# Nine token normalisations with the variance taken per token on the partitions, table loads moved, weight split moved to GpSimd

### What does this kernel compute?

```python
def _layernorm(x, axis=-1, eps=1e-05):
    m = jnp.mean(x, axis=axis, keepdims=True)
    v = jnp.var(x, axis=axis, keepdims=True)
    return (x - m) / jnp.sqrt(v + eps)
...
h = h + _L0_attn_ref(_layernorm(h), ...)   # linear attention
h = h + _L0_ffn_ref(_layernorm(h), ...)    # switch experts (f0)
h = h + _L1_attn_ref(_layernorm(h), ...)   # row attention (a1)
h = h + _L1_ffn_ref(_layernorm(h), ...)    # top-2 experts (f1)
h = h + _L2_attn_ref(_layernorm(h), ...)   # scan attention (a2)
h = h + _L2_ffn_ref(_layernorm(h), ...)    # three-layer experts (f2)
h = h + _L3_attn_ref(_layernorm(h), ...)   # Mamba (a3), with two layer norms inside
h = h + _L3_ffn_ref(_layernorm(h), ...)    # top-2 experts (f3)
```

### Which lines change?

Nine of the ten norms (all but that of linear attention, which keeps the old form as `wide_norm_*`) now use the chunk's squares as the stationary operand: three small matmuls per chunk give the variance as a 114x2 tile, tokens on the partitions and one column per sequence. Ln and Exp work on 114x6 per chunk. The result is spread back over the features by six matmuls per chunk, each with one column of it broadcast to 64 columns as weights and a 114x114 identity as the moving operand, into the banks that held the variance before. VectorE copies the centred chunks from PSUM to SBUF, since the product now reads the spread values from PSUM. The filler matmul in the norm goes. TensorE's order is variance 0, 1, spread 0, variance 2, spread 1, 2. The table for Ln and Exp is loaded at the end of the stages that used another one, and in the first stage. In `experts2` the split of the weights runs on GpSimd in two halves.

```diff
--- before.py
+++ after.py
@@ -29,6 +29,7 @@
 NV, NN = 64, 16
 CAPACITY = 321
 EPS = 1e-5
+VAR = 400
 LAST = NTOK - (NCH - 1) * CH
 MAIN = NTOK - 1
 BLOCKS = [(0, 9), (9, 16)]
@@ -104,6 +105,8 @@
 
         self.ln_centred, self.ln_square, self.ln_var = self.sem("ln_centred"), self.sem("ln_square"), self.sem("ln_var")
         self.ln_log, self.ln_rstd, self.ln_out = self.sem("ln_log"), self.sem("ln_rstd"), self.sem("ln_out")
+        self.ln_exp, self.ln_copied = self.sem("ln_exp"), self.sem("ln_copied")
+        self.tok_log, self.tok_rs = sb("tok_log", [TT, 2 * NT]), sb("tok_rs", [TT, 2 * NT])
         self.norms = 0
         self.stage_sems, self.cleared = [], []
 
@@ -154,11 +157,9 @@
 
 
 
-def norm_tensor(chip, k, src, ready=None):
+def wide_norm_tensor(chip, k, src):
     nc, pe = chip.nc, chip.nc.tensor
     for c in range(NCH):
-        if ready is not None:
-            pe.wait_ge(ready, c + 1)
         nc.tensor.matmul(chip.pa[:, c, 0:CH], chip.w("centre"), chunk(src, c),
                          start=True, stop=True).then_inc(chip.ln_centred, 1)
     for c in range(NCH):
@@ -168,12 +169,60 @@
     keep_clock(chip, chip.psum[:, 7], 1)
 
 
-def norm_vector(chip, k, out, then=None):
+def norm_tensor(chip, k, src, ready=None):
+
+
+
+    nc, pe = chip.nc, chip.nc.tensor
+    for c in range(NCH):
+        if ready is not None:
+            pe.wait_ge(ready, c + 1)
+        nc.tensor.matmul(chip.pa[:, c, 0:CH], chip.w("centre"), chunk(src, c),
+                         start=True, stop=True).then_inc(chip.ln_centred, 1)
+
+    def variance(c):
+        pe.wait_ge(chip.ln_square, NCH * k + c + 1)
+        for j in range(3):
+            last = nc.tensor.matmul(chip.pb[0:TT, c, VAR + 2 * j:VAR + 2 * j + 2], chip.sq[:, TT * (3 * c + j):TT * (3 * c + j + 1)],
+                                    chip.w("mean")[:, 0:128:64], start=True, stop=True)
+        last.then_inc(chip.ln_var, 1)
+
+    def spread(c):
+        pe.wait_ge(chip.ln_exp, NCH * (k - 1) + c + 1)
+        for j in range(3):
+            for b in range(NB):
+                at = 2 * (3 * c + j) + b
+                last = nc.tensor.matmul(chip.pb[64 * b:64 * b + 64, c, TT * j:TT * j + TT],
+                                        chip.tok_rs[:, at:at + 1].to_broadcast([TT, 64]), chip.w("ident", rows=TT, cols=TT),
+                                        start=True, stop=True, skip_group_check=True)
+        last.then_inc(chip.ln_rstd, 1)
+
+    variance(0)
+    variance(1)
+    spread(0)
+    variance(2)
+    spread(1)
+    spread(2)
+
+
+def wide_norm_vector(chip, k, out):
     nc, v = chip.nc, chip.nc.vector
     for c in range(NCH):
         v.wait_ge(chip.ln_rstd, NCH * k + c + 1)
         nc.vector.tensor_tensor(chunk(out, c), chip.pa[:, c, 0:CH], chunk(chip.rs, c),
                                 ALU.mult).then_inc(chip.ln_out, 1)
+
+
+def norm_vector(chip, k, out, then=None):
+    nc, v = chip.nc, chip.nc.vector
+    for c in range(NCH):
+        v.wait_ge(chip.ln_square, NCH * k + c + 1)
+        nc.vector.tensor_copy(chunk(chip.rs, c), chip.pa[:, c, 0:CH]).then_inc(chip.ln_copied, 1)
+    for c in range(NCH):
+        v.wait_ge(chip.ln_copied, NCH * (k - 1) + c + 1)
+        v.wait_ge(chip.ln_rstd, NCH * k + c + 1)
+        nc.vector.tensor_tensor(chunk(out, c), chip.pb[:, c, 0:CH], chunk(chip.rs, c),
+                                ALU.mult).then_inc(chip.ln_out, 1)
         if then is not None:
             then(c)
 
@@ -196,23 +245,47 @@
         act_func_set_id=table_set, name=nc.get_next_instruction_name(), engine=mybir.EngineType.Activation))
 
 
-def norm_scalar(chip, k, twice=False, loaded=False):
+def wide_norm_scalar(chip, k):
 
 
     nc, a = chip.nc, chip.nc.scalar
-    eps = chip.w("eps", first=1 if twice else 0, cols=1)
-    if not loaded:
-        load_functions(nc, EXP_LN)
+    eps = chip.w("eps", cols=1)
     for c in range(NCH):
         a.wait_ge(chip.ln_centred, NCH * k + c + 1)
         nc.scalar.activation(chunk(chip.sq, c), chip.pa[:, c, 0:CH], ACT.Square).then_inc(chip.ln_square, 1)
     for c in range(NCH):
         a.wait_ge(chip.ln_var, NCH * k + c + 1)
         nc.scalar.activation(chunk(chip.sq, c), chip.pb[:, c, 0:CH], ACT.Ln, bias=eps,
-                             scale=1.0 + EPS if twice else 1.0).then_inc(chip.ln_log, 1)
+                             scale=1.0).then_inc(chip.ln_log, 1)
         a.wait_ge(chip.ln_log, NCH * k + c + 1)
         nc.scalar.activation(chunk(chip.rs, c), chunk(chip.sq, c), ACT.Exp,
                              scale=-0.5).then_inc(chip.ln_rstd, 1)
+
+
+
+
+def norm_scalar(chip, k, twice=False):
+
+
+    nc, a = chip.nc, chip.nc.scalar
+    eps = chip.w("eps", rows=TT, first=1 if twice else 0, cols=1)
+
+    def square(c):
+        a.wait_ge(chip.ln_centred, NCH * k + c + 1)
+        nc.scalar.activation(chunk(chip.sq, c), chip.pa[:, c, 0:CH], ACT.Square).then_inc(chip.ln_square, 1)
+
+    def rstd(c):
+        of = slice(6 * c, 6 * c + 6)
+        a.wait_ge(chip.ln_var, NCH * k + c + 1)
+        nc.scalar.activation(chip.tok_log[:, of], chip.pb[0:TT, c, VAR:VAR + 6], ACT.Ln, bias=eps,
+                             scale=1.0 + EPS if twice else 1.0).then_inc(chip.ln_log, 1)
+        a.wait_ge(chip.ln_log, NCH * k + c + 1)
+        nc.scalar.activation(chip.tok_rs[:, of], chip.tok_log[:, of], ACT.Exp, scale=-0.5).then_inc(chip.ln_exp, 1)
+
+    for c in range(NCH):
+        square(c)
+    for c in range(NCH):
+        rstd(c)
 
 
 
@@ -270,6 +343,7 @@
                 act.dma_start(dft[32 * g:32 * g + 18, :], small[0:18, at:at + 16]).then_inc(s_dft, 16)
             act.dma_start(xe[:, :, :], xedge).then_inc(s_e, 16)
             act.dma_start(chip.h[:, 0:1], cls2).then_inc(s_cls, 16)
+            load_functions(nc, EXP_LN)
             act.wait_ge(s_wp, 1)
             for half in range(2):
                 patch_weights(nc.scalar.copy, half, 0).then_inc(s_wl, 1)
@@ -344,7 +418,7 @@
 
         @block.tensor
         def _(pe):
-            norm_tensor(chip, k_ln, chip.h)
+            wide_norm_tensor(chip, k_ln, chip.h)
             chip.need(pe, 1)
             for c in range(NCH):
                 pe.wait_ge(chip.ln_out, NCH * k_ln + c + 1)
@@ -394,7 +468,7 @@
 
         @block.scalar
         def _(act):
-            norm_scalar(chip, k_ln)
+            wide_norm_scalar(chip, k_ln)
             for c in range(NCH):
                 nc.scalar.activation(chunk(sq2, c), pb[:, c, 0:CH], ACT.Ln, bias=chip.w("eps", first=1, cols=1),
                                      scale=1.0 + EPS).then_inc(s_log2, 1)
@@ -423,7 +498,7 @@
             for c in range(NCH):
                 v.wait_ge(chip.ln_square, NCH * k_ln + c + 1)
                 last = steps.mark(nc.vector.tensor_copy(chunk(xc, c), pa[:, c, 0:CH]))
-            norm_vector(chip, k_ln, chip.xl)
+            wide_norm_vector(chip, k_ln, chip.xl)
             chip.need(v, 1)
             v.wait_ge(s_step, last)
             for c in range(NCH):
@@ -608,7 +683,7 @@
         gs, ge = sb(name + "gs", [P, GATE_RING, CH]), sb(name + "ge", [P, 2, CH])
         r = route_tiles(chip, sb, name, n_e, n_rows)
         s = {x: chip.stage_sem(name + "_" + x) for x in
-             ("logits", "d", "exp", "gap", "weights", "gates", "rows", "rows_f", "rows_sb", "total", "high", "low",
+             ("logits", "d", "exp", "gap", "weights", "gates", "rows", "rows_f", "rows_sb", "total", "high", "low", "whigh",
               "wsplit", "first", "act", "second", "zero", "spread", "spread_sb",
               "scaled", "added", "const", "const_sb", "written", "done", "step")}
         if switch:
@@ -661,12 +736,11 @@
                 last = nc.tensor.matmul(pc[0:TT, 1, e2 * j:e2 * j + e2], chip.xl[:, TT * j:TT * j + TT],
                                         chip.w(name + "_gate"), start=True, stop=True)
             last.then_inc(s["logits"], 1)
-            pe.wait_ge(s["wsplit"], 1)
-
             def first(n):
 
                 q, c, e, h = unit(n)
                 pe.wait_ge(s["low"], NB * (c + 1))
+                pe.wait_ge(s["wsplit"], 1 + e // (n_e // 2))
                 if n >= 2:
                     pe.wait_ge(s["act"], n - 1)
                 for b in range(NB):
@@ -800,9 +874,18 @@
                 for m in (n, n + 1):
                     if m % hc == 0:
                         gate_sb(m // hc)
+            if kind == "mask":
+                load_functions(nc, EXP_LN)
 
         @block.gpsimd
         def _(pool):
+            pool.wait_ge(slab_loaded, 16)
+            for half in range(2):
+                of = slice(n_e // 2 * half, n_e // 2 * (half + 1))
+                nc.gpsimd.tensor_copy(wsp[:, of, 0], first_w[:, of]).then_inc(s["whigh"], 1)
+                pool.wait_ge(s["whigh"], half + 1)
+                nc.gpsimd.tensor_tensor(wsp[:, of, 1], first_w[:, of], wsp[:, of, 0].bitcast(F32), ALU.subtract
+                                        ).then_inc(s["wsplit"], 1)
```

(20 more changed lines are left out.)

### Where does the old version spend its time?

The page is one execution under the profiler, slowest core; times in us unless marked ns, Lnnn a source line. Parts: engine busy times, 40 slices in busy tenths (PEclk is TensorE's granted clock), DMA queues, the critical chain, the costliest instruction groups (busy, mean ns, idle before and its releaser), DMA issues. The chain is left out here.

```text
span 622.0 us, 6930 instructions
## 1 busy us (share of the span) xinstructions
PE 529.7 (85%) x2142; PEld 286.2 (46%) x2150; DVE 336.7 (54%) x481; ACT 319.9 (51%) x507; POOL 130.4 (21%) x93
## 2 busy tenths in 40 slices
PE   4998899999999898969999898587775777799796
PEld 2355665663665663435655454232222222356551
DVE  0064541415345634562623377899996999646434
ACT  1184765662353874704144489345552555277573
POOL 0001000000000056000000001446663666300056
PEclk9999868999999999988799998879997999997899
DMA  8900000000000000002000100000000000000000
GB/s 302 417 5 2 1 1 0 1 1 2 1 1 1 1 0 2 0 1 90 1 0 0 33 36 0 0 1 0 0 1 0 0 0 0 0 0 2 0 13 24
DMA packets 2981, 14.57 MB, mean 23 GB/s; under 512 B 576, under 2 KB 1216, under 8 KB 2056
## 3 DMA queue, kind: packets, MB, share of 16 engines
q1 hardware_dynamic: 2556, 14.13, 5.9%
q10 hardware_dynamic: 396, 0.07, 0.1%
HBM read 13.68 MB, written 0.52 MB: 23 GB/s over the span
## 5 line engine op out<-in xcount | busy, mean ns | idle before, releaser
L1598 POOL TENSOR_TENSOR a3pr<-a3hst,a3cs 128x1024 f32<-128x1024 f32 x32 | 75.4, 2356 | 56.8 <-DVE a3hst L1677 56.8
L1677 DVE TENSOR_TENSOR_SCAN a3hst<-psum,a3h,a3dbx 128x1024 f32<-128x1024 f32 x32 | 75.2, 2350 | 9.7 <-DVE a3dbx L1673 9.2
L185 PE MATMUL psum<-small 128*128 128x342 f32 x204 | 70.5, 497 | 0.0
L1547 ACT ACTIVATE psum<-a3dt,a3an 128x1024 f32<-128x1024 f32 x32 | 35.8, 1118 | 55.2 <-DVE a3hst L1677 55.1
L1434 PE MATMUL psum<-a3pr,small 128*128 128x512 f32 x128 | 60.3, 593 | 3.4 <-POOL a3pr L1598 3.4
L185 PEld LDWEIGHTS psum<-small 128*128 128x128 f32 x204 | 42.1, 211 | 25.5 <-issue 9.9
L770 ACT ACTIVATE f0hs<-psum,f0slab 128x684 f32<-128x684 f32 x48 | 37.6, 828 | 24.7 <-PE psum L674 24.7
L674 PE MATMUL psum<-f0xsplit,f0wsplit 128*128 128x342 f32 x192 | 40.7, 360 | 3.6 <-ACT f0hs L770 2.7
L1673 DVE TENSOR_TENSOR a3dbx<-a3u,psum 128x1024 f32<-128x1024 f32 x32 | 38.3, 1197 | 4.9 <-remote 4.2
L674 PEld LDWEIGHTS psum<-f0xsplit,f0wsplit 128*128 128x128 f32 x192 | 33.3, 210 | 15.0 <-issue 11.6
L195 ACT ACT_TABLE_LOAD x12 | 15.4, 1283 | 46.8 <-PEq L904 14.1
(11 more groups left out here) (359 smaller groups left out, 932.3 us busy)
## 6 DMA issues: line engine op xcount, KB each, us to landing
xt<-x_dram SPq DMA_DIRECT2D x2, 1152.0 KB, 8.3
f0slab<-f_slab_dram SPq DMA_DIRECT2D x1, 1804.0 KB, 17.9
xt<-x_dram SPq DMA_DIRECT2D x2, 896.0 KB, 12.3
f2slab<-f_slab_dram SPq DMA_DIRECT2D x1, 1350.0 KB, 6.4
f1slab<-f_slab_dram SPq DMA_DIRECT2D x1, 1032.0 KB, 23.1
f3slab<-f_slab_dram SPq DMA_DIRECT2D x1, 1032.0 KB, 25.1
a3sel<-selbc_dram SPq DMA_DIRECT2D x1, 1024.0 KB, 4.9
small<-small_dram SPq DMA_DIRECT2D x1, 786.5 KB, 19.4
```

Source lines behind the costliest of these rows:

```text
L185: chip.nc.tensor.matmul(bank[:, 0:CH], chip.w("ident"), chip.small[:, 0:CH], start=True, stop=True, skip_group_check=True)
L1547: nc.scalar.activation(da_at, dt[:, b, 1:NTOK], ACT.Exp, scale=an[:, bass.ds(2 * i + k, 1)]).then_inc(s["da"], 1)
L1598: nc.gpsimd.tensor_tensor(pr[:, k], hst[:, k], cs[:, k], ALU.mult).then_inc(s["prod"], 1)
L1677: nc.vector.tensor_tensor_scan(hst[:, k], da_at, dbx[:, k], h0[:, b, bass.ds(2 * i + k, 1)], ALU.mult, ALU.add).then_inc(s["scan"], 1)
```

### What were the times without the change?

| | before |
|---|---|
| time, median of 3 | 621.86 us (621.58 to 623.2) |
| profiled execution: its own time, its span | 623.74 us, 622.0 us |
| busy PE / PEld | 529.7 / 286.2 us |
| busy DVE / ACT / POOL | 336.7 / 319.9 / 130.4 us |
| instructions PE / PEld / DVE / ACT / POOL | 2142 / 2150 / 481 / 507 / 93 |
| ACT table loads by hand (L195) | 12, 1283 ns each |
| mean granted TensorE clock | 0.94 of full speed |

### What did the forecast say?

TensorE's small matmuls and loads, no longer ScalarE, were to bound the norms. Nine norms summed to about +16 us, or +6 with overlapping spread halves; it took +12, predicting 634 us, range 620 to 641.

### What happened to the run time?

Change in run time: +3.6%.

| | before | changed |
|---|---|---|
| time, median of 6 | 621.72 us (618.99 to 623.2) | 644.62 us (641.79 to 646.29) |
| ratio to before | | 1.0363, 95% interval 1.0329 to 1.0396 |
| profiled execution: its own time, its span | 623.74, 622.0 us | 641.79, 640.0 us |
| busy PE / PEld | 529.7 / 286.2 us | 549.5 / 312.0 us |
| busy DVE / ACT / POOL | 336.7 / 319.9 / 130.4 us | 345.4 / 302.8 / 143.7 us |

ScalarE lost 17 us of work, and the kernel took 23 us more. The forecast was 634 us, from 620 to 641.

A forecast was written before the change was run, and what follows sets the result against it.

The forecast's parts named there:

- TensorE, not ScalarE, would set the pace: In the norms: six wide ScalarE activations go, six of about 0.22 us follow; TensorE's added matmuls end the last product 1.5 us later.
- the sum itself: Over nine norms: expert stages 5, row attention, scan, third experts and Mamba's first 9, Mamba's inner 3, less 0.5: about +16 us.
- The price of the spread: On TensorE in each norm: twelve 64-column loads per chunk at 0.09 us each, so 1.1 us a chunk.
- a chunk in 0.6 to 0.8 us: On TensorE in the norms: if both halves of a spread overlap and a chunk takes this long, the sum falls to +6 us.
- its first sum of 16: Over the nine norms, with the spread at 1.1 us a chunk: about +16 us; the forecast then took +12.
- the sum with the cheap spread: Over the nine norms, with a spread chunk at 0.6 to 0.8 us: +6 us.
- The price of the variance: On TensorE in each norm: six 128x114 loads per chunk, 0.68 us before, about 0.6 us back to back.
- the stage's own matmuls and fillers would queue behind the norm: On TensorE after the norm: logits and projections queue behind the spreads, 1.6 to 2.6 us later; fillers in row attention and Mamba too.
- the moved table load would bring almost nothing: At the norm's head: the ScalarE table load goes, but TensorE is busy centring meanwhile, so under 0.1 us is saved per stage.
- the split on GpSimd would be free: In the expert stages: GpSimd's split ends before or soon after it is needed; VectorE was waiting for rstd anyway.

### Why was the prediction wrong: the direction held, the clock was missing from the sum?

The kernel was forecast at 634 us, 620 to 641, and took 644.62. The forecast was that TensorE, not ScalarE, would set the pace of the norms after the change. That held: VectorE's last products waited for TensorE's spread matmuls, where before they had waited for ScalarE's Exp. With the nine norms alone put back to their wide form the kernel took 626.6 us, a ratio to before of 1.0073 instead of 1.0363.

**The main cause of the loss is the form of the norm on TensorE, and about half of the loss hangs on the clock.** The step of the prediction that failed is the sum itself: every small matmul and weight load was priced with durations from stretches at full clock, and the forecast had no term for the clock. In the changed kernel the scan stage's norm ran at a granted clock of 0.50 for twelve microseconds on end, although TensorE counted as busy in 4.00 us of each 4.00, and the kernel before had 1.00 after its first four microseconds in the same place. Mamba's first norm had 0.50 for ten microseconds, where the kernel before had 1.00. Two runs together show that this is cause and not company. With six fillers put into TensorE's idle time ahead of these two norms the kernel took 632.4 us, 12 us less (ratio to before 1.0161, 1.0096 to 1.0227), and 11.8 us of it are found in these two stages; the same fillers in the kernel before did nothing (0.9987, 0.9956 to 1.0019). In the scan stage a start at half clock delayed the stage's own projections by 5.0 us behind the new norm and by 1.4 us behind the old one. One of four executions with the fillers still took 643.65 us, at a mean clock of 0.926 instead of 0.946 to 0.953.

With only the variance's moving operand widened from 2 to 128 columns, the same number of matmuls, the kernel took 633.71 us, 11 us less (1.0172, 1.0095 to 1.0248), at a mean clock of 0.947 to 0.958 instead of 0.924 to 0.935. This is evidence for the narrow matmuls as what the clock is lost under, but weaker. In the scan stage the clock was back before the first widened matmul ran, so there it proves nothing. In Mamba's first norm it rose under the widened matmuls, 6.1 us after the start, and with the narrow ones only after 11.0. In one of Mamba's two inner norms it fell from 1.00 to 0.50 with the narrow matmuls while TensorE had no gap, in each of four profiles, and in neither with the widened ones. But moving the weight split back to VectorE, which changes no matmul, raised the mean clock to 0.943 to 0.949 as well. How much of the 11 us is the width and how much is that the stages began at other moments was not parted.

Narrow matmuls do not always leave the clock low: with fewer fillers behind the norms it came back within Mamba's norm, and fell within row attention's. What decides between these was not settled. The Trainium skill's page "TensorE: Matmul & The Clock Gate", section "What's actually happening", says that the throttled clock is the default and that activity of the engine releases it. The trace agrees with two levels, 0.50 and 1.00. It differs if the profile's busy time is taken for the activity: the clock stayed at 0.50 through twelve microseconds that the profile counts as busy throughout, and the measurement decides.

**The price of the spread was too high.** It was put at 1.1 us a chunk, from eight 64-column loads that stood among matmuls of 342 columns. At full clock the matmuls of one spread took 0.81 us and those of two 1.48, and the last product of a norm came 0.4 us later than before, not 1.5 us. The forecast had named this case, a chunk in 0.6 to 0.8 us, and its sum for it was 6 us above before; it took 12, between that and its first sum of 16. So this error made the forecast too slow and hid a part of what was missing: by the sum with the cheap spread, 17 of the 23 us had no term.

**The price of the variance was about right:** 0.6 us a chunk forecast, 1.27 us for two chunks and 0.76 for one alone measured at full clock.

**That the stage's own matmuls and fillers would queue behind the norm was right,** and the 1.6 to 2.6 us forecast for it somewhat high: at full clock the logits ended 0.9 us later, the projections of the scan and Mamba stages started 1.4 and 1.5 us later, the transposes of row attention 1.8. In row attention the transposes start 9.46 us after the centring instead of 7.63, and their operand was ready at 7.84: fillers stood before them. Without three of the fillers there and the three in Mamba the kernel took 638.95 us, 6 us less, though the clock moved as well in that run. In Mamba, compared with a profile that has the fillers and the same clock in this norm, the projections started 1.0 us sooner without them.

**That the moved table load would bring almost nothing was right as far as the trace shows it:** in the switch experts' stage the matmul behind the centring started 1.80 us after it with the load ahead of the squares, and 1.80 us after it without.

**That the split on GpSimd would be free was wrong.** It was argued that VectorE was waiting at that time anyway. But the second half of the split runs on into VectorE's own subtractions behind the norm: one of 0.51 us took 1.78 us in the changed kernel and 2.29 us with wide norms beside the same split, and none was stretched with the split back on VectorE. The Trainium skill's page "SBUF — State Buffer", section "Who interferes with whom", says that a VectorE instruction with two SBUF inputs contends with a GpSimd instruction that reads SBUF; the trace agrees, as both are of that kind, and in the top-2 experts' stage ahead of the scan, where GpSimd had ended its split 1.8 us before, none was longer than 0.51 us. What the split costs is less sure: with it and the moved loads, but without the new norms, the kernel took 0.4 to 1.0% more than before; with it alone undone the changed kernel took 636.6 us, 8 us less, with a wide interval (1.0148 to 1.0266) and with the higher clock named above. With wide norms the stretched subtractions account for 1.8 us of it in the first experts' stage and 0.9 us in the last; the rest, and how much of it is clock, is open.

The parts do not add up one by one. What a stage loses to the clock depends on where the clock happened to stand, and that differs between executions: the first experts' stage was 3 us shorter in the changed kernel, with a mean clock of 0.97 instead of 0.92, and the difference lay behind the norm and the split. What is read of single stages is of one execution each; the ratios of several runs are what the causes rest on.

### What carries over to other kernels?

Price a row of narrow matmuls twice, at full and at half clock, and look at the granted clock where it is to go: in this kernel they kept TensorE busy at half speed after an idle stretch, and the clock fell under them without one. If the clock matters there, try fillers in the idle time ahead of them, which won back 12 us here, or a wide moving operand (128 columns instead of 2 cost 0.2 us for twelve, and that kernel was 11 us shorter). Judge by the times of several executions and their mean clock, and check in the trace that the clock turned where the edit acts and not before it. Taking work off an engine that waits for another brings nothing by itself; ask what new place in whose queue the replacement takes, and what the work that moved to GpSimd will overlap with on VectorE.

### What did the runs show of the hardware that was not expected?

- A granted clock of 0.50 for twelve microseconds under a TensorE that was busy 4.00 of every 4.00 us, some seven of them under moving operands of 2 and of 114 columns (the latter on 64 columns of weights).
- A fall of the granted clock from 1.00 to 0.50 in Mamba's first inner norm, under the same matmuls, while TensorE had no gap; with 128 columns in place of the 2 it stayed at 1.00 there.
- An edit that changed no matmul (the weight split back on VectorE) went with a mean granted clock of 0.943 to 0.949 instead of 0.924 to 0.935.
- Twelve fp32 weight loads of 114x64 took 0.59 us at full clock, 0.05 each, and 1.05 us at half clock; six of 128x114 took 0.68 us.
- A VectorE subtraction of 64x342 fp32, 0.51 us by itself, took up to 2.29 us beside a GpSimd subtraction of 2.17 us.
